# A two-layer graph network on one core: order of the node update, and which engine issues the loads of nodes in the setup

### What does this kernel compute?

```python
h = jnp.maximum(_layernorm(x, axis=-1), 0.0)                      # setup
# _L0_gnn_ref(h):
edge_input = jnp.concatenate([x[src], edge_attr], axis=-1)
messages = _gelu(edge_input @ mW1 + mb1) @ mW2 + mb2
gates = jax.nn.sigmoid(_gelu(edge_input @ gW1 + gb1) @ gW2 + gb2)
aggregated = jax.ops.segment_sum(messages * gates, dst, num_segments=x.shape[0])
combined = jnp.concatenate([x, aggregated], axis=-1)
update = _gelu(combined @ uW1 + ub1) @ uW2 + ub2                  # node update
h = x + update
mu = jnp.mean(h, axis=-1, keepdims=True)
var = jnp.mean(jnp.square(h - mu), axis=-1, keepdims=True)
return (h - mu) * jax.lax.rsqrt(var + 1e-05) * ln_g + ln_b
# outside:
x = x + _L0_gnn_ref(...)
h = jnp.maximum(_layernorm(x, axis=-1), 0.0)                      # "new h"
x = x + _L1_gnn_ref(h, ...)   # two layers, each: h @ W ("the table"), scatter, gate, mix
```

### What does the change do?

In the node update PE transposes the new h of chunk c−1 ahead of the hidden layer of chunk c+1; the table rows of chunk c−1 stay behind it. ScalarE copies those transposes ahead of its GELU of chunk c+1. VectorE scales the table of chunk c−2 and makes the new h of chunk c−1 ahead of the first norm of chunk c. In the setup GpSimd issues the loads of the nodes of chunks 2 to 13, ahead of its inverse root, where SP issued them ahead of its stores of the table of chunk c−2; they have semaphores of their own.

```diff
@@ semaphores
         s_x_in = [sem(f"x_in{p}") for p in range(2)]
+        s_x_more = [sem(f"x_more{p}") for p in range(2)]
@@ SP, setup
             def source(c, p, pair):
-                if not is_at(c, CHUNKS - 2, CHUNKS - 1):
-                    sp.wait_ge(s_src, LN_STATS * c + LN_CENTRE)
-                    sp.dma_start(x_c[p][:, :], chunk(io["x"], c + 2)).then_inc(s_x_in[p], 16)
                 if not is_at(c, 0, 1):
                     table(c - 2, p)
@@ GpSimd, setup
             def source(c, p, pair):
+                if not is_at(c, CHUNKS - 2, CHUNKS - 1):
+                    pool.wait_ge(s_src, LN_STATS * c + LN_CENTRE)
+                    pool.dma_start(x_c[p][:, :], chunk(io["x"], c + 2)).then_inc(s_x_more[p], 16)
                 pool.wait_ge(s_src, c * LN_STATS + LN_STATS)
                 inverse_root(4 * p + 3, p).then_inc(s_src_pow, 1)
@@ PE, update
                 last.then_inc(s_up_mm, 1)
+                if not is_at(c, 0):
+                    new_h(c - 1, 1 - p)
                 if not is_at(c, CHUNKS - 1):
                     hidden(c + 1, 1 - p, pair + p)
                 if not is_at(c, 0):
-                    new_h(c - 1, 1 - p)
                     pe.wait_ge(s_up_ht, 4 * (c - 1) + 2)
                     table_rows(c - 1, 1 - p, 0)
@@ ScalarE, update
             def update(c, p, pair):
+                if not is_at(c, 0):
+                    new_h(c - 1, 1 - p, pair - (1 - p))
                 if not is_at(c, CHUNKS - 1):
                     hidden(c + 1)
-                if not is_at(c, 0):
-                    new_h(c - 1, 1 - p, pair - (1 - p))
@@ VectorE, setup
             def source(c, p, pair):
                 do = Steps(dve, s_src, c * LN_STATS)
-                dve.wait_ge(s_x_in[p], 16 * pair + 16)
+                if is_at(c, 0, 1):
+                    dve.wait_ge(s_x_in[p], 16)
+                else:
+                    dve.wait_ge(s_x_more[p], 16 * pair)
@@ VectorE, update
             def update(c, p, pair):
-                first_norm(c, p, pair)
                 if not is_at(c, 0, 1):
                     scale_table(c - 2, p, 0)
                 if not is_at(c, 0):
                     new_h(c - 1, 1 - p)
+                first_norm(c, p, pair)
                 degrees(c)
                 second_norm(c, p)
```

### What does the profiler show before the change?

One profiled execution on the slowest core, in us unless ns is written; L12 is line 12 of the kernel. 1 busy time (PEld: TensorE's weight loads), 2 busy tenths in 40 slices (PEclk: granted clock), 3 DMA queues, 4 the chain that ended last, 5 costly groups with the idle time before them and its releaser, 6 DMA issues.

```text
span 9155.9 us, 158918 instructions
## 1 busy us (share of the span) xinstructions
PE 7686.5 (84%) x40104; PEld 5162.3 (56%) x40104; DVE 5136.9 (56%) x17514; ACT 2950.1 (32%) x6502; POOL 6746.9 (74%) x6696
## 2 busy tenths in 40 slices
PE   5568888777888787877689999999978999999996
PEld 4344444444444444444466666666656666666664
DVE  6668888888888888888623333333232333333323
ACT  4456766666666666666200000000000000000000
POOL 4777777777777777776577777777757777777774
PEclk8789999999999999999699999999978999999997
DMA  5347777777777777776478888888867888888886
GB/s 173 90 134 222 224 223 219 216 217 220 217 222 219 216 219 218 220 217 195 146 250 284 278 278 277 278 278 274 270 228 233 274 282 279 272 278 279 274 271 224
DMA packets 1318280, 2149.87 MB, mean 235 GB/s; under 512 B 306427, under 2 KB 1058444, under 8 KB 1317948
## 3 DMA queue, kind: packets, MB, share of 16 engines
q10 hardware_dynamic: 142208, 986.64, 30.8%
q1 hardware_dynamic: 915436, 684.95, 25.4%
q0 software_dynamic: 260560, 477.49, 19.6%
HBM read 1587.45 MB, written 560.99 MB: 235 GB/s over the span
## 4 chain that ended last, share of the span: by engine, by line
POOL 53%; issue 30%; DMA 7%; PE 4%; DVE 2%; POOLq 1%; ACT 1%; DVEq 0%; SPq 0%; ACTq 0%
POOL hid L918 20%; POOL hid L963 16%; POOL feat_in L963 12%; POOL rows_more L963 6%; DMA hid<-src_table,src_ids 4%; PE bd L1170 1%; DMA hid<-conv_table,hid 1%; PE sg L1157 1%; POOLq L537 1%; DMA src_ids<-in_src 1%; DMA feat_in<-conv_table,hid 1%; ACT msg L1289 0%; PE sg L1127 0%; DMA out_nodes<-s_c 0%; DVE hid L1579 0%
## 5 line engine op out<-in xcount | busy, mean ns | idle before, releaser
L918 POOL DMA_INDIRECT hid<-src_table,src_ids x3127 | 3175.0, 1015 | 994.2 <-issue 941.5
L1170 PE MATMUL bd<-ring,table_sb 128*96 128x280 f32 x13720 | 3403.9, 408 | 1.9
L1170 PEld LDWEIGHTS bd<-ring,table_sb 128*96 128x96 f32 x13720 | 2268.9, 167 | 1040.7 <-issue 128.9
L963 POOL DMA_INDIRECT hid<-conv_table,hid x1724 | 1691.6, 981 | 551.0 <-issue 536.0
L1066 PE MATMUL bd<-one_hot_dst,one_hot_src 128*128 128x343 bf16 x8400 | 1465.9, 311 | 476.0 <-DVE one_hot_src L1623 283.1
L1066 PEld LDWEIGHTS bd<-one_hot_dst,one_hot_src 128*128 128x128 bf16 x8400 | 718.7, 97 | 1254.5 <-DVE one_hot_src L1623 727.3
L963 POOL DMA_INDIRECT feat_in<-conv_table,hid x1152 | 1148.6, 997 | 351.1 <-issue 350.2
L1297 ACT ACTIVATE blocks<-bd 128x686 f32<-128x686 f32 x1400 | 1105.0, 789 | 409.2 <-PE bd L1066 409.2
L1864 DVE TENSOR_TENSOR conv_hot<-iota_now,hid 128x512 f32<-128x512 f32 x144 | 100.3, 696 | 1942.2 <-DMA hid<-in_weight 1942.2
L1402 ACT ACTIVATE side_out<-bd,side_flag 96x280 f32<-96x280 f32 x70 | 34.2, 489 | 3339.9 <-PE bd L1170 3339.9
L1276 ACT ACTIVATE hid<-hid 128x768 f32<-128x768 f32 x784 | 660.9, 843 | 988.9 <-DVE hid L1579 961.0
(11 more groups left out here) (229 smaller groups left out, 6566.5 us busy)
## 6 DMA issues: line engine op xcount, KB each, us to landing
ring<-adjacency ACTq DMA_DIRECT2D x980, 980.0 KB
adjacency<-blocks SPq DMA_DIRECT2D x700, 686.0 KB
attr<-in_attr SPq DMA_DIRECT2D x392, 128.0 KB
hid<-src_table,src_ids POOLq DMA_INDIRECT x3127
hid<-conv_table,hid POOLq DMA_INDIRECT x1724
feat_in<-conv_table,hid POOLq DMA_INDIRECT x1152
conv_table<-table_sb SPq DMA_DIRECT2D x28, 336.0 KB, 2.6
feat_half<-feat_keep SPq DMA_DIRECT2D x56, 168.0 KB
```

The source lines that it names most:

```text
L918: pool.indirect_dma_start(out=hid[s][:, t, :], out_offset=None, in_=src_rows, in_offset=bass.IndirectOffsetOnAxis(ap=src_ids[s // 2][:, j: ...
L963: pool.indirect_dma_start(out=conv_g[j][slot][:, t, :], out_offset=None, in_=conv_rows[l], in_offset=bass.IndirectOffsetOnAxis(ap=conv_ids ...
L1170: op = nc.tensor.matmul(side_ps, table_sb[:, D * k:D * (k + 1)], ring[slot][:, :, QUAD_FANS * b:QUAD_FANS * (b + 1)], start=(k == 0), stop ...
```

### How fast was the old version?

| | |
|---|---|
| median of 3 runs | 9146.67 us (9141.38 to 9157.9) |
| the profiled execution | 9157.81 us, span 9155.9 us |
| busy: PE, PEld | 7686.5 us (84%), 5162.3 us (56%) |
| busy: DVE, ACT, POOL | 5136.9 us (56%), 2950.1 us (32%), 6746.9 us (74%) |
| chain that ended last | POOL 53%, issue 30%, DMA 7%, PE 4%, DVE 2% |
| DMA | 2149.87 MB, mean 235 GB/s |

### What was predicted before the run?

The prediction took a serial VectorE and GpSimd chain to bound the node update, gathers untouched: 9146.7 + 17 (update) − 5 (setup) = 9159 us, between 9142 and 9176; within 0.2%: 0.57, slower 0.35, faster 0.08.

### Faster or slower?

About level: a run takes 0.19% more time than it did.

| | before | after |
|---|---|---|
| median of 37 runs | 9150.63 us (9133.91 to 9175.49) | 9168.55 us (9154.73 to 9186.8) |
| ratio, 95% interval | | 1.0019 [1.0013, 1.0024] |
| span of the profiled execution | 9155.9 us | 9165.0 us |

The change costs about 17 us (0.0019 of 9150), between 12 and 22. Totals of the page hardly show it: VectorE is busy for 5157.1 us (56%, as before), PE for 7686.2 us (84%, as before).

The account below looks back on a forecast made before the run.

Parts of the forecast that it names:

- one serial chain: Node update: with new h ahead of the first norm, VectorE and GpSimd's work between first norms becomes serial, 14.7 us a chunk.
- PE's own cycle: Node update: with ScalarE's GELU out of PE's wait for the transposed h, PE's cycle falls to about 12 us.
- The size of the chain: Node update: first norm 3.9, power 1.5, second norm 6.6, power 1.5, new h 0.8, releases 0.4: 14.7 us a chunk.
- the 0.2 for the overlap: Node update: allowance for a small dinv multiply and GpSimd's add of b overlapping VectorE, raising 1.1 to 1.3 us a chunk.
- the 3.9: Node update: time in us of the first norm up to its power, a term of the serial chain.
- +17 us for the update: Node update: 1.3 us more a chunk over thirteen chunks.
- The setup: Setup: GpSimd issuing the loads of nodes removes VectorE's wait behind SP's table stores, taken as −5 us.
- a ceiling of 13: Setup: most the loads could give, some 13 us, if a 3.4 us wait recurs at every third chunk.
- The other side: Update stays at 13.6 us a chunk, add of b off the squares; setup gives 13 us: 9134 us; no separate chance.
- The sum: Whole kernel: 9146.7 + 17 for the update − 5 for the setup = 9159 us.

### Why was the prediction right?

**What decides the time.** The main cost is VectorE's new order in the node update, the stage in which PE, ScalarE, VectorE and GpSimd work on 14 chunks of nodes: with it VectorE and GpSimd wait for each other in turn, and a chunk takes 15.60 us instead of 13.57, some 26 us in 13 chunks. GpSimd's loads of nodes in the setup give about 6 back; the whole is +17 us (ratio 1.0019 [1.0013, 1.0024]). The update's new order alone took 20 us more than the kernel before (ratio 1.0022 [1.0013, 1.0031]); from the last gather ahead of the update to the first behind it 257.1 us passed, where two traces with the old order have 233.2 and 228.8. The loads alone took 7 us less (ratio 0.9992 [0.9982, 1.0002], so by the time alone it isn't certain that they help) and shortened the setup's loop from 77.1 to 70.3 us. The sum of the two, +20 − 7 = +13, lies inside the interval of the whole, 12 to 22.

**That VectorE and GpSimd would become one serial chain: right.** GpSimd makes the inverse roots (powers) that both norms need. The prediction said that with new h (the last norm's output for the chunk before) ahead of the first norm, nothing of the next chunk is left to fill GpSimd's power, so the chain from one first norm to the next sets the chunk. The chain that ended last left PE and ran through GpSimd, at 15.60 us a chunk. With VectorE's order changed alone the chunk was 15.6 us too. With PE's and ScalarE's order changed alone it was 17.2 us, a circle of another kind: PE waited for a new h that VectorE made only behind a first norm that needed PE. That PE's own cycle would fall to about 12 us stays untested, since in each run something else set the chunk.

**The size of the chain: too small.** The prediction added up 14.7 us: 3.9 for the first norm, 1.5 and 1.5 for the powers, 6.6 for the second norm, 0.8 for new h, 0.4 for releases; for a small multiply and for a stretch where GpSimd's add of b (the norm's offset) overlaps VectorE it allowed 0.2 more. Measured are 3.1, 1.5, 1.5, 7.2 and 2.25, with the releases inside them. The mis-sized terms are new h and the second norm, taken from rows in which GpSimd stood elsewhere, and the 0.2 for the overlap. New h (0.85 us) now starts 0.07 us behind GpSimd's add of b (1.60 us) and ends 0.72 us after it, at 2.25. The add of the residual (0.86 us), in the second norm, meets GpSimd's clearing of the accumulator and takes 1.47. The first norm's squares, which met the add of b before (0.86 to 2.17 us, median 1.72 over twelve chunks), are free of it at 0.86: the 3.9 lost 0.8. So +17 us for the update was forecast and 24 to 29 measured.

**What the excess is made of.** With the add of b cut to one seventh, a chunk took 14.40 us, and with the clearing cut as well 13.78 us, against 13.57 before the change. The two overlaps are thus 1.8 of the 2.0 us: the serial chain, free of them, is hardly longer than what PE and VectorE had needed. The prediction saw the chain and gave nearly the whole cost to its length. In the old order VectorE was delayed by the add of b too, on its squares, but that mostly cost nothing: of the fourteen chunks in the trace of the kernel before, four have the delayed squares on the chain that ended last, at 1.82, 2.09, 2.10 and 2.13 us, which is 4.7 us in all above their 0.86. In the serial chain each delay counts, in every chunk. Not tried: the same two cuts in the kernel before; by those four rows they should give it 4.7 us at most, an estimate.

The Trainium skill has the overlaps: by its page "SBUF — State Buffer", section "Who interferes with whom", a VectorE instruction with two SBUF inputs contends with a GpSimd instruction that reads SBUF. By the same section the shared pair of ports is an exclusive lock, so that the second to issue waits for the first. The traces agree: VectorE's operation ended 0.72 us after GpSimd's in all three cases (clearing, whole add, add cut to a seventh), whatever GpSimd's took (1.17, 1.60 and 0.39 us). They agree the other way round too: in the kernel before, squares that started at 4392.38 us, 0.16 us ahead of the add of b, kept their 0.86 us, and the add took 2.16 instead of 1.60.

**The setup: right, and nearly as sized.** Predicted were −5 us, with a ceiling of 13 because ScalarE, PE and the stores stood close behind. The waits for nodes, 13.7 us in all, went to nothing (0.8 us in one trace), and the loop came down from 76.5 to 80.3 us in four traces to 70.3 to 71.3 in four others. That the ceiling met the 13.7 is chance: it supposed a wait of 3.4 us at every third chunk, and there were nine waits of 1.5 us in the mean. Issuing a load cost GpSimd 0.6 us at a time when it waited for VectorE. Of the gain, none is seen in the trace of the changed kernel, whose first gather came at 131.1 us against 131.5: there one conversion on VectorE, ahead of the loop and not part of the change, took 12.30 us instead of 1.79, and the loop began 4.8 us later. In the three other traces with these loads it began at 44.1 to 44.6 us, and the first gather came at 125.1 to 126.7.

**The other side.** The prediction's strongest way to a faster kernel was that the add of b would leave the squares and the chunk stay at 13.6 us. The squares were freed, but the add fell on new h instead, where it cost 1.4 us.

**The sum: inside the range, in part by luck.** +17 − 5 gave +12 and 9159 us; measured are +17 and 9168.55. The path was right, but the +17 for the update came near its measure because errors went against each other: the 3.9 us for the first norm held 0.8 us of an overlap that the new order removes, the releases were put at 0.4 us and add little, and overlaps of 2.0 us on new h and the residual were put at 0.2. From rows free of any overlap the chain is 13.8 us, or +0.2 us a chunk, which would have given some +3 us for the update.

**Where a single trace misleads.** The edge pass, whose code is the same everywhere, took from 4125.9 to 4164.7 us in six traces, and 4227.7 and 4218.6 us in the two of the last chip. The 13 us by which it was shorter after the change are within this scatter; the difference of the two spans, 9.1 us, therefore says less than the stretches that changed.

### What carries over to other kernels?

Where two in-order engines hand work to and fro, write down one period as a chain: a piece moved ahead of another takes away what filled the wait, and if the chain is then serial, its sum is the period. Take the durations for that sum from rows in which the same neighbours run beside them, or add what the neighbour's operation takes: here two GpSimd operations of 1.2 and 1.6 us, nearly free in one order, cost 1.8 us a chunk in another. A gain of a few microseconds in a kernel whose gathers scatter by tens is shown by the stretch of the trace, with the part that changed run alone, and in more than one trace: one slow operation ahead of the setup's loop hid its whole gain in the first.

### What did the runs show of the hardware?

A VectorE operation with two inputs in SBUF that starts behind a GpSimd operation doesn't share time with it: it ended 0.72 us after GpSimd's, near its own 0.86 us, in the three kinds of pair above. An operation of GpSimd that starts behind such a one of VectorE is the one delayed: the kernel before has, for the add of b, 2.16 us instead of 1.60.

```profile
4392.38 0.86 DVE L1794 TENSOR_TENSOR m_c<-t_c 128x672 f32<-128x672 f32 x1
4392.54 2.16 POOL L933 TENSOR_TENSOR x_c<-x_c,ln_b 128x672 f32<-128x672 f32 x1
```

A VectorE operation with one input in PSUM wasn't delayed: with only PE's and ScalarE's order changed, the first norm's add from PSUM ran under GpSimd's add of b at its usual 0.92 us for two.

```profile
4485.66 1.60 POOL L933 TENSOR_TENSOR x_c<-x_c,ln_b 128x672 f32<-128x672 f32 x1
4485.97 0.92 DVE L1790 TENSOR_TENSOR t_c<-sg,buf_h 128x384 f32<-128x384 f32 x2 [1.84 <-PE sg L1127]
```

The same kernel, the one before, took 9135.88 us on one chip and 9220.23 us on another (medians of 27 and 13 runs).
